# Modulation of the first tile pair between the bias tiles, all basis loads in the count stage, a fourth bias buffer

**Profiler page.** How to read it: one execution, slowest core, us unless ns; L and a number is a source line. 1 busy time by engine, 2 the same in 40 slices (tenths; PEclk the granted TensorE clock), 3 DMA queues, 4 the chain that set the end, 5 groups by cost and what they waited for, 6 DMA issues and landing times.

```text
span 2350.8 us, 36257 instructions
## 1 busy us (share of the span) xinstructions
PE 2202.4 (94%) x13797; PEld 1899.8 (81%) x13797; DVE 1593.8 (68%) x3322; ACT 1119.3 (48%) x1806; POOL 546.2 (23%) x401
## 2 busy tenths in 40 slices
PE   2889968999999999999999999999999999999998
PEld 1456647899988889988888998898899888877887
DVE  9989986478776458877646887763787774244233
ACT  5146652377743347763335775233677533222321
POOL 6000000066510026650003663000566200000000
PEclk9899978999999999999999999999999999999999
DMA  9899963111031011003102003111110421062034
GB/s 253 220 250 253 274 203 123 44 31 44 1 113 66 21 52 44 22 37 101 52 20 65 22 23 98 64 37 31 44 44 1 134 73 29 17 103 43 1 69 105
DMA packets 110945, 189.56 MB, mean 81 GB/s; under 512 B 57893, under 2 KB 58341, under 8 KB 103099
## 3 DMA queue, kind: packets, MB, share of 16 engines
q1 hardware_dynamic: 106776, 180.47, 28.9%
q10 hardware_dynamic: 4003, 6.79, 1.1%
HBM read 155.16 MB, written 32.07 MB: 80 GB/s over the span
## 4 chain that ended last, share of the span: by engine, by line
PE 75%; DVE 11%; issue 5%; ACT 5%; DMA 2%; DVEq 1%; SPq 1%; POOL 0%; ACTq 0%; POOLq 0%
PE PS L1043 10%; PE PS L1071 9%; PE PS L962 6%; PE PS L964 6%; PE PS L963 6%; PE PS L1057 6%; PE PS L948 5%; PE PS L952 4%; PE PS L949 4%; PE PS L1199 4%; PE PS L1209 4%; PE PS L859 3%; PE PS L812 2%; ACT prob L1433 1%; DMA basis_t<-in_L_gnn_basis_dram 1%
## 5 line engine op out<-in xcount | busy, mean ns | idle before, releaser
L793 POOL TENSOR_SCALAR prob<-prob,inv_den 125x1000 f32<-125x1000 f32 x160 | 444.5, 2778 | 0.0
L781 POOL TENSOR_TENSOR rstd<-var_eps,neg_half 125x2 f32<-125x2 f32 x45 | 35.4, 787 | 907.1 <-DVE var_eps L1596 907.1
L1433 ACT ACTIVATE prob<-prob,neg_max 125x1254 f32<-125x1254 f32 x160 | 215.5, 1347 | 56.9 <-DVE neg_max L1936 56.7
L1931 DVE CUSTOM_DVE_ANT_0 prob<-PS,sbias 125x1254 f32<-125x1254 f32 x160 | 233.0, 1456 | 11.0 <-issue 8.4
L1071 PE MATMUL PS<-pT_hi,v_hi 125*128 125x250 f32 x800 | 236.0, 295 | 0.0
L1950 DVE TENSOR_TENSOR pT_lo<-PS,pT_hi 125x1000 fp32r<-125x1000 f32 x160 | 191.1, 1194 | 51.2 <-ACT pT_hi L1450 51.2
L1071 PE MATMUL PS<-pT_lo,v_hi 125*128 125x250 f32 x800 | 224.1, 280 | 0.0
L1071 PE MATMUL PS<-pT_hi,v_lo 125*128 125x250 f32 x800 | 222.3, 278 | 0.0
L1057 PE MATMUL PS<-ident,prob 125*125 125x125 f32 x1600 | 201.7, 273 | 5.6 <-DVE pT_lo L1953 5.5
L1057 PEld LDWEIGHTS PS<-ident,prob 125*125 125x125 f32 x1600 | 196.1, 189 | 12.6 <-issue 7.6
L1448 ACT ACTIVATE pT_hi<-PS 125x1000 fp32r<-125x1000 f32 x160 | 161.8, 1011 | 82.7 <-PE PS L1057 82.7
(11 more groups left out here) (330 smaller groups left out, 5628.2 us busy)
## 6 DMA issues: line engine op xcount, KB each, us to landing
basis_t<-in_L_gnn_basis_dram SPq DMA_DIRECT2D x80, 768.0 KB, 12.5
sbias<-score_bias SPq DMA_DIRECT2D x40, 548.6 KB
adj<-adj SPq DMA_DIRECT2D x20, 546.9 KB
w_lo_raw<-in_L_gnn_m_w_dram SPq DMA_DIRECT2D x8, 1024.0 KB, 6.5
score_bias<-biases SPq DMA_DIRECT2D x10, 548.6 KB
adj<-count SPq DMA_DIRECT2D x10, 546.9 KB
xc<-x_lat SPq DMA_DIRECT2D x12, 448.0 KB
x_first<-x_lat SPq DMA_DIRECT2D x10, 448.0 KB
```

The costliest lines, as they stand in the source:

```text
L793: pool.tensor_scalar(prob[u % 3][:, 0:SPLIT], prob[u % 3][:, 0:SPLIT], inv_den[0:T, u % 4:u % 4 + 1], None, ALU.mult)\
L1433: act.activation(prob[u % 3][:], prob[u % 3][:], ACT.Exp, bias=neg_max[0:T, u % 4:u % 4 + 1], accum_out=den[0:T, u % 4:u % 4 + 1]).then_in ...
L1931: v.tensor_tensor_reduce(prob[u % 3][:].rearrange("p (j s) -> p j s", j=3), PS[0:T, 0:3, 0:SB], sbias[p % 2][a][:].rearrange("p (j s) -> p ...
```

**Starting point.**

| what | value |
| --- | --- |
| time, median of 3 runs | 2348.47 us (2347.6 to 2351.25) |
| the profiled execution's own time | 2352.55 us |
| its span in the trace | 2350.8 us |
| TensorE busy | 2202.4 us (94%) |
| VectorE busy | 1593.8 us (68%) |
| ScalarE busy | 1119.3 us (48%) |
| DMA, mean | 81 GB/s |

**Computes.**

```python
def _cond_layer_norm(x, cond, sw, sb, bw, bb):
    mu = jnp.mean(x, axis=-1, keepdims=True)
    var = jnp.var(x, axis=-1, keepdims=True)
    xn = (x - mu) * jax.lax.rsqrt(var + EPS)
    scale = cond @ sw + sb
    bias = cond @ bw + bb
    return xn * (1.0 + scale) + bias
...
for i in range(NUM_BLOCKS):
    y = _cond_layer_norm(x, cond, s1_w[i], s1_b[i], b1_w[i], b1_b[i])
    y = _sparse_attention(y, src, dst, wq[i], bq[i], wk[i], bk[i], wv[i], bv[i], wo[i], bo[i])
    x = x + y
    y = _cond_layer_norm(x, cond, s2_w[i], s2_b[i], b2_w[i], b2_b[i])
    y = jax.nn.relu(y @ m_w1[i] + m_b1[i]) @ m_w2[i] + m_b2[i]
    x = x + y
...
# sparse attention: a softmax over the edges of each source node
scores = jnp.einsum('ehd,ehd->eh', q[src], k[dst])
...
# relational layer
w = jnp.einsum('rb,bio->rio', att, basis)
```

**Change tried.** The last basis load moves from the bias stage into the count stage, which now has 50 of the loads, spread evenly over the 98 groups. The bias tiles rotate through four buffers in place of three. TensorE's modulation matmuls and transposes of the first pair stand after the transposes of bias tiles 3, 5 and 7, in the PSUM banks 6 and 7 that the basis matrices leave; VectorE's and ScalarE's parts stand between bias tiles likewise. The split of the query weights moves from the middle of the bias stage behind it. ScalarE waits for the stores from the fourth buffer before it writes queries over it.

```diff
--- before.py
+++ after.py
@@ -290,12 +290,13 @@
         biases = [m(f"biases{i}", [T, SW]) for i in range(2)]
         csum = [m(f"csum{i}", [T, NT, T]) for i in range(2)]
         logs = [m(f"logs{i}", [T, N]) for i in range(2)]
+        last_biases = m("biases3", [T, SW])
         m.at = max(m.at, SORT_END)
         group_tile = m("group_tile", [1, NG], i32)
         assert m.at <= W_OUT
 
         m = Map(TOP + 2048)
-        biases.append(m("biases2", [T, SW]))
+        biases += [m("biases2", [T, SW]), last_biases]
         assert m.at <= TOP + 4 * 4 * D
 
         PS = ctx.enter_context(nc.psum_tensor("PS", [128, 8, 512], fp32))
@@ -409,8 +410,8 @@
          adj_stored) = map(plain, (
              "hot_ready", "group_out", "count_ps", "count_added", "node_no_ready", "csum_ready", "csumT_ps", "logs_ready",
              "sbias_ready", "adj_stored"))
-        sbias_stored = [plain(f"sbias_stored{i}") for i in range(3)]
-        SBIAS_TILES = [len(range(i, NT, 3)) for i in range(3)]
+        sbias_stored = [plain(f"sbias_stored{i}") for i in range(4)]
+        SBIAS_TILES = [len(range(i, NT, 4)) for i in range(4)]
 
         (r_small_in, r_rows_ready, r_x1_ready, r_h_ready,
          r_hT_ps, r_hT_hi, r_hT_lo, r_gate_ps, r_gate_exp, r_gate, r_mm_ps, r_m_hi, r_m_lo, r_self_out,
@@ -476,7 +477,7 @@
         SORT_BATCHES = -(-EC // SORT_BATCH)
         LOADS_FIRST = NBG
         LOADS_SORT = [2 + b % 2 for b in range(SORT_BATCHES)]
-        LOADS_COUNT = [n % 2 for n in range(NG)]
+        LOADS_COUNT = [50 * (n + 1) // NG - 50 * n // NG for n in range(NG)]
         ROWS = ((0, 112), (112, T))
         CH = ((0, 418), (418, 416), (834, 416))
         NW = 2 * (D // GR)
@@ -484,7 +485,7 @@
         SPLIT_AT = (3, 5, 7)
         AGG_BANK, GATE_BANK, TERM_BANK, TURN_BANK = (5, 0), 1, 2, 6
         LOADS_BIAS = NL - LOADS_FIRST - sum(LOADS_SORT) - sum(LOADS_COUNT)
-        assert 0 <= LOADS_BIAS <= NT
+        assert LOADS_BIAS == 0
 
         adj = adj.rearrange("n p k t -> (n p k t)").rearrange("(p k s) -> p k s", p=T, k=NB)
         rel_w = rel_w.rearrange("l a b d -> (l a b) d").rearrange("(l n m) d -> l n m d", l=2, m=128)
@@ -580,9 +581,9 @@
                     sp.dma_start(adj[r0:r1, k, :], count[r0:r1, k, 0:N]).then_inc(adj_stored, 16)
                 sp.wait_ge(sbias_ready, t + 1)
                 for r0, r1 in ROWS:
-                    sp.dma_start(score_bias[t, r0:r1, :], biases[t % 3][r0:r1, :]).then_inc(sbias_stored[t % 3], 16)
+                    sp.dma_start(score_bias[t, r0:r1, :], biases[t % 4][r0:r1, :]).then_inc(sbias_stored[t % 4], 16)
             wait(sp, w_lo_done, "setup", 0)
-            for i in range(3):
+            for i in range(4):
                 sp.wait_ge(sbias_stored[i], 32 * SBIAS_TILES[i])
             load_w(0, wo, wo_raw, 0)
 
@@ -862,18 +863,6 @@
                 relation_loads(load, LOADS_COUNT[n])
                 load += LOADS_COUNT[n]
 
-            pe.wait_ge(group_out, NG)
-            for t in range(NT):
-                pe.wait_ge(csum_ready, t + 1)
-                if t >= 2:
-                    pe.wait_ge(logs_ready, t - 1)
-                for k in range(NT):
-                    g = pe.transpose(PS[0:T, 3 * (t % 2) + k // 4, T * (k % 4):T * (k % 4 + 1)],
-                                     csum[t % 2][:, k, :], ident[0:T, 0:T])
-                g.then_inc(csumT_ps, 1)
-                if t < LOADS_BIAS:
-                    relation_loads(load, 1)
-                    load += 1
             assert load == NL
 
             def mods(p, a, mod, bank):
@@ -916,12 +905,14 @@
                         wait(pe, y_ready, lay - 1, mlp_y(NP - 1, 1))
                 else:
                     wait(pe, y_ready, lay, attention_y(0, 0))
-                mods(0, a, mod3[0], 4)
+                mods(0, a, mod3[0], 4 if lay else 6)
 
             def first_transposed(lay, a):
 
                 if lay:
                     wait(pe, yT_lo_done, lay - 1, mlp_y(NP - 1, a))
+                else:
+                    wait(pe, y_ready, lay, attention_y(0, 1))
                 transposed(lay, attention_y(0, a), a, yt[0], 6)
 
             def mlp_mods(lay, p, a):
@@ -983,12 +974,24 @@
                                      ident[0:T, 0:T])
                 g.then_inc(r_hT_ps, 1)
 
+            pe.wait_ge(group_out, NG)
+            for t in range(NT):
+                pe.wait_ge(csum_ready, t + 1)
+                if t >= 2:
+                    pe.wait_ge(logs_ready, t - 1)
+                for k in range(NT):
+                    g = pe.transpose(PS[0:T, 3 * (t % 2) + k // 4, T * (k % 4):T * (k % 4 + 1)],
+                                     csum[t % 2][:, k, :], ident[0:T, 0:T])
+                g.then_inc(csumT_ps, 1)
+                if t == 3:
+                    pe.wait_ge(basis_out, NW)
+                    first_mods(0, 0)
+                if t == 5:
+                    first_mods(0, 1)
+                if t == 7:
+                    for a in range(2):
+                        first_transposed(0, a)
             pe.wait_ge(logs_ready, NT)
-            pe.wait_ge(basis_out, NW)
-            for a in range(2):
-                first_mods(0, a)
-            for a in range(2):
-                first_transposed(0, a)
 
             for lay in range(LAYERS):
                 last = lay + 1 == LAYERS
@@ -1329,6 +1332,15 @@
                     .then_inc(group_out, 1)
                 loads_follow(LOADS_COUNT[n])
 
+            def yT_high(lay, i, a, dst_t, bank):
+                wait(act, yT_ps, lay, i)
+                act.activation(dst_t[:, :, T * a:T * (a + 1)],
+                               PS[:, bank + a, 0:4 * T].rearrange("p (c t) -> p c t", c=4), ACT.Copy)\
+                    .then_inc(yT_hi_done.sem, 1)
+
+            while loads_done[1] < NW:
+                store_weights(loads_done[1])
+                loads_done[1] += 1
             act.wait_ge(count_added, NG)
             for t in range(NT):
                 act.wait_ge(csumT_ps, t + 1)
@@ -1341,22 +1353,10 @@
                     .then_inc(logs_ready, 1)
                 if t == 1:
                     w_high(wk_hi, wk_raw, 0, "setup", 0)
-                if t == 3:
-                    w_high(wq_hi, wq_raw, 2, "setup", 0)
-                if t < LOADS_BIAS:
-                    loads_follow(1)
-            while loads_done[1] < NW:
-                store_weights(loads_done[1])
-                loads_done[1] += 1
-
-            def yT_high(lay, i, a, dst_t, bank):
-                wait(act, yT_ps, lay, i)
-                act.activation(dst_t[:, :, T * a:T * (a + 1)],
-                               PS[:, bank + a, 0:4 * T].rearrange("p (c t) -> p c t", c=4), ACT.Copy)\
-                    .then_inc(yT_hi_done.sem, 1)
-
-            for a in range(2):
-                yT_high(0, attention_y(0, a), a, yT_hi[0], 6)
+                if t == 8:
+                    for a in range(2):
+                        yT_high(0, attention_y(0, a), a, yT_hi[0], 6)
+            w_high(wq_hi, wq_raw, 2, "setup", 0)
             w_high(wv_hi, wv_raw, 1, "setup", 0)
             for i in range(4):
                 act.wait_ge(w_stored[i], 16 * (NW // 4))
@@ -1408,6 +1408,8 @@
                         wait(act, k_ps, lay, 4 * p + c)
                         act.activation(k_hi[:, c, cols], PS[:, qkv_bank(k_lo_done, 4 * p + c), 0:W],
                                        ACT.Identity, bias=cols_all[:, 0, H * lay + c:H * lay + c + 1]).then_inc(k_hi_done.sem, 1)
+                    if lay == p == 0:
+                        act.wait_ge(sbias_stored[3], 32 * SBIAS_TILES[3])
                     for c in range(4):
                         wait(act, q_ps, lay, 4 * p + c)
                         act.activation(q_raw[:, c, cols], PS[:, qkv_bank(q_done, 4 * p + c), 0:W],
@@ -1778,15 +1780,15 @@
                 return v.tensor_tensor(row3[32 - r:33 - r, :], raw, row3[r:r + 1, :].bitcast(fp32), ALU.subtract)
 
 
-            for i in range(3):
+            for i in range(4):
                 v.memset(biases[i][:, N:SW], NONE)
 
             def score_biases(t):
 
                 v.wait_ge(logs_ready, t + 1)
-                if t >= 3:
-                    v.wait_ge(sbias_stored[t % 3], 32 * (t // 3))
-                v.scalar_tensor_tensor(biases[t % 3][:, 0:N], logs[t % 2][:], NONE / math.log(TINY), logs[t % 2][:],
+                if t >= 4:
+                    v.wait_ge(sbias_stored[t % 4], 32 * (t // 4))
+                v.scalar_tensor_tensor(biases[t % 4][:, 0:N], logs[t % 2][:], NONE / math.log(TINY), logs[t % 2][:],
                                        ALU.mult, ALU.min).then_inc(sbias_ready, 1)
 
             def both_relations(t):
@@ -1801,19 +1803,20 @@
                     both_relations(t + 1)
                 if t:
                     score_biases(t - 1)
-                if t == 1:
+                if t == 0:
                     wait(v, x_loaded[0], "setup", 1)
                     norm_stats(x_first, "setup", 0)
```

(15 more changed lines are left out.)

**Forecast.** VectorE's in-order queue with its waits, not TensorE, was taken to bound the stretch before layer 0's first projections. Its 8.7 us idle, less 1.5 kept and 1.1 for the load, gave 6.1 us off: 2342.4 us, 2338.0 to 2347.0 in 8 of 10.

**Effect.** About level: a run takes 0.19% less time than it did.

The kernel after the change takes 2346.28 us (median of 20 runs), the kernel before 2350.64 us (median of 20 runs, taken beside them). The ratio is 0.9981, with a 95% interval of 0.9974 to 0.9987: 4.4 us faster, between 3.1 and 6.1 us. It is faster beyond the noise, by just under 0.2%.

The account below looks back on a forecast made before the run.

Parts of the forecast that it names:

- the sum: From the last edge group to layer 0's first projections: 8.7 - 1.5 - 1.1 = 6.1 us come off.
- VectorE's queue sets the end of the stretch: Up to layer 0's first projections, VectorE's in-order queue with its waits, not TensorE, sets the end; 8.7 us idle.
- 8.7 us of idle time, less 1.5 that stay, as VectorE's gain: VectorE's idle time across three windows, filled by reordering; 1.5 us left for the first logarithm and the handovers.
- the second weight split and the second normalisation: VectorE work still ahead, holding K evictions and the second pair's modulation, though K may start about 8 us sooner.
- Afterwards TensorE is nearly full and should carry it to the end: After the reordered stretch, TensorE has little idle time, so VectorE's gain of 6.1 us lasts to the end.
- the sentence on the slower side: Stores end no earlier, ScalarE waits before its first K eviction, idle TensorE's clock drops; with the extra load about 2351 us.
- Stores also start sooner: In the bias stage, the 1.88 us basis load no longer precedes stores; with the fourth buffer, the 3.15 us wait goes.
- About 1.1 us for the load in the count stage: The moved last basis load returns as about 1.06 us in the count stage, where TensorE is dense.

**Why the prediction was right, and where its sum was off.**

The prediction said 2342.4 us, 6.1 us under the 2348.47 before, and faster by over 0.2% as the likeliest case. Measured were 2346.28 us against 2350.64, a ratio of 0.9981 (0.9974 to 0.9987): faster, by 4.4 us, inside its range, and a little under the 0.2% that it held likeliest to be passed. The direction held, and so did the mechanism up to the start of Q; the sum was 1.7 us too high. That it came so near is in part luck: VectorE gained more than the sum counted, and the stores and the clock, which it counted at nothing, took more than that back.

**The main cause of what was measured:** VectorE's waits in the bias stage went. From the start of the bias stage to the end of the second pair's first modulation its idle time fell from 8.9 to 0.6 us, and so TensorE's first Q projection starts 48.9 us after that start in place of 57.0, 8.1 us sooner. (K, Q and V are the key, query and value projections of the first pair of tiles, the first work behind the bias stage.) Of these, 2.7 us are given back, since TensorE stood waiting ahead of Q and then ran Q at a mean clock of 0.66 (8.5 us for what takes 5.7 at the full one). The stretch from the start of the bias stage to the second V eviction is 5.4 us shorter (69.3 to 63.9), and behind it nothing changed (1966.9 and 1967.2 us).

**VectorE's queue sets the end of the stretch.** Right in the main. Its modulation of the second pair's first tile, the last work ahead of its first K eviction, ended 55.7 us after the start before, and 46.9 after. But after the change it is not what Q waits for last: VectorE then waits 1.36 us for ScalarE's K eviction, which stands behind the stores of the edge counts and is released by them 47.8 us after the start. With the counts stored early that wait is gone, and VectorE's queue holds Q; in that run VectorE itself ended 1.5 us later, most of it through a slow clock at the first transposes, so that Q started no sooner (49.4 for 48.9 us).

**8.7 us of idle time, less 1.5 that stay, as VectorE's gain.** Too careful: over the same work 8.9 us of idle time fell to 0.6, and VectorE reached the end of the second pair's first modulation 8.8 us sooner, where the sum counted 7.2. That the second weight split and the second normalisation would hold the second pair's modulation although K starts far sooner also held: K came 12.0 us sooner, Q only 8.1.

**"Afterwards TensorE is nearly full and should carry it to the end."** This is the step that failed. The gain was taken at VectorE and carried over whole, with the clock left out. K starts early, ends at about 354.4 us, and then TensorE waits until 360.6. When Q begins its clock has fallen from 2.4 to 1.2 GHz, and it comes back at about 366.5 us, some 6 us into Q. With TensorE kept busy by 48 matmuls that nothing reads, the clock stayed at 1.00 and the way from Q to the second V eviction took 12.4 us in place of 15.0. The prediction did name a falling clock behind the count stores, in the sentence on the slower side, but as a matter of another case; it was in this one, and worth 2.6 us. (Before, it was K that ran slow, at a mean clock of 0.73.) The Trainium skill tells of this in "TensorE: Matmul & The Clock Gate", section "HAM oscillation — how this bites in real kernels": a wait for a DMA between bursts of matmuls lets the clock fall, and the next burst starts cold. The trace agrees, with 0.66 in the window behind the wait, which here is one for the count stores and for VectorE.

**"Stores also start sooner", and the fourth buffer.** These were to remove the wait of the bias tiles for their stores. The direction was right, and the parts of the change were not told apart. They stand in for each other: the last basis load moved to the count stage shortens the stretch by 3.8 us alone, the fourth buffer and the new place of the modulation by 3.9 without it, and all together by 5.4, not 7.7. Load and buffer with the modulation at its old place have 5.0 already, load and new place with three buffers 5.2. The new place starts K 7.6 us sooner and Q 3.1, and the cold clock takes 2.7 of that. VectorE's own waits go with the new place, whatever the load does: it ends the second pair's first modulation 46.9 us after the start with the load moved or put back, and at the old place at 51.3 with load and buffer and at 52.6 with the load alone. The load's place brings the count stores forward: with the load put back ScalarE waits 10.7 us for them in place of 7.9, and Q starts 2.8 us later.

**About 1.1 us for the load in the count stage.** Not settled. From the first to the last edge matmul it takes 176.9 us before and 178.0 after. With 49 loads it is 176.9 and 176.8 us in the two kernels that have them; with 50 it lies between 176.6 and 181.6 us in six, in four of them between 177.6 and 178.2. 5.4 less 1.1 would be 4.3, close to the 4.4 measured, but a scatter of this size in one trace of each kernel doesn't show it.

**What to carry to other kernels.**

An engine's idle time can be worked out of a stage only as far as the next engine's wait: look for who holds the work behind it (here VectorE's queue and a store, 1.4 us apart), and don't add up what several parts of a change bring, when each removes the same wait. When a change starts matmuls sooner and leaves a wait behind them, price the clock too: the matmuls behind a 6 us wait ran at half speed for some 6 us. Where whole runs scatter by more than the change is worth, compare a stretch of the trace that begins and ends at the same instructions.

**What the runs showed of the hardware that wasn't expected.**

In all eight traces the stretch ahead of the change, which is full of basis loads, ended between 309.3 and 319.3 us, with no visible order by the change: a scatter twice as large as the gain. Behind the second V eviction the same work took 1965.4 us in the kernel with the load alone (2341.8 - 376.36) and 1973.4 us in the one with load and buffer (2353.3 - 379.88), though nothing there differs; between 2000 and 2100 us, the granted clock was 0.98 in the former, as in the kernel before and after, and 0.95 in the latter. At the first transposes of the bias stage it was 1.00 in the change and 0.50 in two kernels whose instructions on TensorE are the same up to there (the change with the counts stored early, and with TensorE kept busy); K started 1.1 us later in both. And the two ways to the same V eviction, a late Q at the full clock (52.0 + 12.3 us) and an early Q at a mean clock of 0.66 (48.9 + 15.0 us), differ by 0.4 us.
